# A fused two-block transformer kernel: the experts one period later, the gate projections inside the first attention, stacking units in turns

**Trace summary.** One profiled execution on the slowest core, in us unless ns is written; L12 is line 12 of the kernel. 1 busy time (PEld: TensorE's weight loads), 2 busy tenths in 40 slices (PEclk: granted clock), 3 DMA queues, 4 the chain that ended last, 5 costly groups with the idle time before them and its releaser, 6 DMA issues. The chain is left out here.

```text
span 3851.0 us, 59362 instructions
## 1 busy us (share of the span) xinstructions
PE 2910.8 (76%) x21376; PEld 1844.2 (48%) x21376; DVE 2275.3 (59%) x6242; ACT 1767.8 (46%) x3072; POOL 929.6 (24%) x896
## 2 busy tenths in 40 slices
PE   1777887877877877877777877777877777877775
PEld 0444555444555544555544555444555544555443
DVE  5456655556655556655556665556655556665544
ACT  0344444544444544544544544544544544544543
POOL 2122212222212222212222222222222222222221
PEclk9888888888988888988888998888998888998886
DMA  2111011111011111011111011111011111011110
GB/s 94 39 35 27 18 38 35 39 38 28 18 37 35 38 38 29 18 36 34 38 38 29 21 33 39 34 38 30 18 35 37 36 38 31 18 34 39 34 36 4
DMA packets 161979, 128.40 MB, mean 33 GB/s; under 512 B 30485, under 2 KB 160921, under 8 KB 161433
## 3 DMA queue, kind: packets, MB, share of 16 engines
q1 hardware_dynamic: 161688, 124.60, 13.0%
HBM read 18.85 MB, written 4.98 MB: 6 GB/s over the span
## 5 line engine op out<-in xcount | busy, mean ns | idle before, releaser
L1384 PE MATMUL work<-w_k,xh 128*128 128x512 f16 x1024 | 341.8, 419 | 103.4 <-DVE x L1297 103.4
L1444 PE MATMUL scores<-arena 128*128 128x256 f16 (+1 forms) x1024 | 270.7, 273 | 131.0 <-DMA arena<-arena 130.9
L1096 DVE COPY o_sb<-pv 128x260 f32<-128x260 f32 x256 | 107.9, 422 | 411.2 <-PE pv L1472 411.1
L757 ACT ACTIVATE probs<-scores 128x768 f32<-128x768 f32 x256 | 207.7, 811 | 301.5 <-PE scores L1446 301.5
L1452 PE MATMUL pv<-probs,vs 128*65 128x256 f32 x1024 | 321.6, 397 | 0.0
L625 POOL TENSOR_TENSOR arena<-arena,root_qk 128x1024 f32<-128x1024 f32 x128 | 239.7, 1906 | 262.8 <-DVE root_qk L961 262.8
L1445 PE MATMUL scores<-q,k 70*128 70x256 f16 (+3 forms) x1024 | 262.3, 275 | 0.0
L671 POOL TENSOR_TENSOR xf<-x 128x256 f32<-128x256 f32 x32 | 19.6, 613 | 1003.5 <-DVE x L1204 1003.5
L716 ACT ACTIVATE tanh_a<-work 128x512 f32<-128x512 f32 x160 | 95.6, 597 | 357.1 <-PE work L1384 357.1
L760 ACT ACTIVATE probs<-scores 128x768 f32<-128x768 f32 x256 | 207.8, 812 | 95.8 <-PE scores L1546 95.6
L1086 DVE SCALAR_TENSOR_TENSOR arena<-work,w_col,arena 128x256 f16<-128x256 f32 x256 | 112.0, 479 | 236.1 <-ACT arena L746 236.0
(11 more groups left out here) (311 smaller groups left out, 7535.3 us busy)
## 6 DMA issues: line engine op xcount, KB each, us to landing
arena<-arena SPq DMA_DIRECT2D x1024, 64.0 KB, 2.0
k<-arena SPq DMA_DIRECT2D x256, 64.0 KB, 2.0
q<-arena SPq DMA_DIRECT2D x256, 64.0 KB, 2.0
x_load<-in_L_attn_x SPq DMA_DIRECT2D x32, 128.0 KB, 2.3
x_keep<-in_L_attn_x SPq DMA_DIRECT2D x32, 128.0 KB, 2.2
out<-x_keep SPq DMA_DIRECT2D x32, 128.0 KB, 1.9
arena<-in_L_attn_kconv_w SPq DMA_DIRECT2D x1, 2048.0 KB
arena<-in_L_attn_vconv_w SPq DMA_DIRECT2D x1, 2048.0 KB
```

The source lines that it names most:

```text
L757: act.activation(probs[slot][:], src, ACT.Exp).then_inc(probs_ready[slot], 1)
L1384: last = pe.matmul(out_ap, lhs(a, j), rhs(b, j), start=start and n == 0, stop=n == total - 1)
L1444: pe.matmul(dst, k1[:, i, p, keys], q1[:, i, p, toks], start=True, stop=False)
```

**Timings so far.**

- measured, median of 3: 3850.29 us (3846.8 to 3863.63)
- the profiled execution: 3852.83 us, span 3851.0 us
- TensorE matmuls busy: 2910.8 us (76%)
- VectorE busy: 2275.3 us (59%)
- ScalarE busy: 1767.8 us (46%)
- GpSimd busy: 929.6 us (24%)
- mean granted TensorE clock: 0.876

**Task.**

```python
x = x + LN(attn_A(LN(x)))   # block A
x = x + LN(ffn(LN(x)))      # block B and the experts
# attn_A: 16 heads of 64
#   q = rms(x@Wq); k = rms(silu(conv4(x@Wk))); v = silu(conv4(x@Wv))
#   scores = q.k/8 + cum[t] - cum[s]    cum = cumsum(log_sigmoid(x@Wf + bf)), causal softmax
#   out = (rms(attn@v) * silu(x@Wg)) @ Wo
# ffn(x): h = rms(x); 16 heads of 8, q and k normalised, causal softmax, x += attn @ wo (first 32 channels 0)
#   xf = rms(x); weights = the best 2 of 4 by softmax(xf@gate)
#   o0 = gelu(xf@e0_up)@e0_down
#   o1 = (silu(xf@e1_w1) * (xf@e1_w2))@e1_down
#   o2 = gelu(gelu(gelu(xf@e2_l1)@e2_l2)@e2_l3)@e2_l4
#   o3 = gelu(gelu(xf@e3_down)@e3_up)@e3_out
#   x += weighted sum (first 32 channels 0)
```

**Change tried.** The experts become a fourth block, E, that runs one period after B, its layers set between the projections of the next sequence's keys and queries; there are then 35 periods instead of 34. The four gate projections move from the projections into the first attention, and the fourth value projection (`v11`) joins the other three after it. The queries get a turned tile of their own, in the space of the attention's output (`o_sb`), and the units are transposed, split and stacked in the order keys 0 and 1, queries 0 and 1, keys 2 and 3, queries 2 and 3. The low parts of the experts' GELU tiles are made by GpSimd instead of VectorE, and the 32-bit GELU tiles lie in the space of the attention's probabilities. The norm of queries and keys on GpSimd is done in two halves. The core of the diff ("..." marks what is left out; the rings' orders follow the stages):

```diff
--- before.py
+++ after.py
@@ -176,7 +180,8 @@
-        turned_hi, turned_lo = pair(region(3))
+        k_turned = pair(region(3))
+        q_turned = [channels(o_sb[:].rearrange("p t h d -> p t (h d)")[:, a, 0:C].bitcast(F16)) for a in range(2)]
         q1, k1 = by_parity(region(4)), by_parity(region(5))
@@ -218,7 +223,7 @@
-        gelu32 = [flow_b[:, 2 * i:2 * i + 2].rearrange("p a n -> p (a n)") for i in range(2)]
+        gelu32 = [pr[:].rearrange("p i t -> p (i t)")[:, 0:2 * T] for pr in probs]
         wo_raw = flow_b[:].rearrange("p a (b d) -> p (a b) d", d=D)
@@ -519,31 +516,36 @@
-            def stack_k(seg):
-                for u in range(4):
-                    stack_unit(seg, u, 0, k_stacked, (k1, k2), (), (), (k1,))
-            def stack_q(seg):
-                for u in range(4):
-                    stack_unit(seg, u, 4, q_stacked, (q2,), (q1,), (q1,), ())
+            def stack_k(seg, u):
+                stack_unit(seg, f"kT{u}", k_turned, u, k_stacked, (k1, k2), (), (), (k1,))
+            def stack_q(seg, u):
+                stack_unit(seg, f"qT{u}", q_turned, u, q_stacked, (q2,), (q1,), (q1,), ())
+            def stack(seg):
+                for units in ((0, 1), (2, 3)):
+                    for u in units:
+                        stack_k(seg, u)
+                    for u in units:
+                        stack_q(seg, u)
             def store(seg):
-                b = batch(seg, "B")
+                b = batch(seg, "E")
                 sp.wait_ge(out_ready.sem, seg.of(out_ready, 1))
...
-            run(sp, ("X", load_x), ("A", load_residual), ("A", stack_k), ("A", stack_q), ("X", move_cum), ("B", store))
+            run(sp, ("X", load_x), ("A", load_residual), ("A", stack), ("E", store), ("X", move_cum))
             sp.wait_ge(out_stored.sem, 16 * NB)
...
-        KG_UNITS = ["k00", "k01", "g00", "g01", "k10", "k11", "v11", "g10", "g11"]
-        V_UNITS = ["v00", "v01", "v10"]
-        LO_PARTS = ("e2a", "e3a", "e0", "e2b", "e2c", "e3b", "e1")
+        KG_UNITS = ["k00", "k01", "k10", "k11", "g00", "g01", "g10", "g11"]
+        V_UNITS = ["v00", "v01", "v10", "v11"]
+        LO_PARTS = ("e2a", "e3a", "e0", "e2b", "e3b", "e2c")
@@ -614,21 +616,21 @@
-            def norm_qk(seg):
+            def norm_qk(seg, half):
                 wait_used(pool, seg, ["q10", "q11"])
...
                 for n, (x_t, done) in enumerate(((ks, k_normed), (qs, q_normed))):
-                    for half in range(2):
-                        hh = slice(half * 8, half * 8 + 8)
-                        heads = x_t.rearrange("p t (h d) -> p t h d", d=DH)[:, :, hh, :]
-                        r = r_qk[:, n, :, hh].unsqueeze(3).broadcast_to([P, TT, H // 2, DH])
-                        pool.tensor_tensor(heads, heads, r, ALU.mult).then_inc(done.sem, 1)
+                    hh = slice(half * 8, half * 8 + 8)
+                    heads = x_t.rearrange("p t (h d) -> p t h d", d=DH)[:, :, hh, :]
+                    r = r_qk[:, n, :, hh].unsqueeze(3).broadcast_to([P, TT, H // 2, DH])
+                    pool.tensor_tensor(heads, heads, r, ALU.mult).then_inc(done.sem, 1)
...
                 if part == 0:
+                    pool.wait_ge(q_normed.sem, seg.of(q_normed, 2))
                     pool.wait_ge(*used(seg, "qT3"))
@@ -665,6 +669,14 @@
+            def gelu_lo(name, dst):
+                def stage(seg):
+                    n, cols = LO_PARTS.index(name), dst.shape[2] * T
+                    pool.wait_ge(*used(seg, name))
+                    pool.tensor_tensor(dst[:, 1].rearrange("p c t -> p (c t)"), gelu32[n % 2][:, 0:cols],
+                                       dst[:, 0].rearrange("p c t -> p (c t)"), ALU.subtract).then_inc(hid_lo.sem, 1)
+                return "E", stage
             def square_x2(seg):
@@ -681,10 +693,12 @@
-            run(pool, ("A", lambda s: square_k(s, 0)), ("X", rstd_a), ("B", norm_b), ("A", lambda s: square_k(s, 1)),
-                ("A", norm_qk), ("B", square_x2), ("A", lambda s: square_o(s, 0)), ("B", route),
-                ("A", lambda s: square_o(s, 1)), ("A", lambda s: square_o(s, 2)), ("A", norm_o),
-                ("A", rstd_o), ("A", rstd_b), ("B", rstd_f))
+            run(pool, ("A", lambda s: square_k(s, 0)), gelu_lo("e2a", h2a), gelu_lo("e3a", h3a), gelu_lo("e0", h0),
+                ("B", square_b), ("A", lambda s: square_k(s, 1)), ("B", norm_b), gelu_lo("e2b", h2b),
+                ("A", lambda s: norm_qk(s, 0)), gelu_lo("e3b", h3b), gelu_lo("e2c", h2c),
+                ("A", lambda s: norm_qk(s, 1)), ("X", rstd_a), ("E", rstd_f), ("B", square_x2), ("A", lambda s: square_o(s, 0)),
+                ("B", route), ("A", lambda s: square_o(s, 1)), ("A", lambda s: square_o(s, 2)), ("A", norm_o),
+                ("A", rstd_o), ("A", rstd_b))
@@ -733,9 +751,6 @@
                     bank, slot = filled(seg, f"{name}{u}")
-                    if name == "qT":
-                        act.wait_ge(k_stacked[u].sem, seg.of(k_stacked[u], 96))
                     if name != "qT":
@@ -752,6 +767,10 @@
                     act.wait_ge(probs_used[slot], n)
+                    if block == "B" and p == 0 and "E" in seg.offset:
+                        act.wait_ge(hid_lo.sem, seg.of(hid_lo, len(LO_PARTS)))
+                        act.wait_ge(e1_lo.sem, seg.of(e1_lo, 1))
                     if block == "A":
@@ -835,20 +854,25 @@
-            gelus = ("e2a", "e3a", "e0", "e2b", "e2c", "e3b")
+            gelus = ("e2a", "e3a", "e0", "e2b", "e3b", "e2c")
...
                 if n >= 2:
-                    act.wait_ge(hid_lo.sem, seg.of(hid_lo, LO_PARTS.index(gelus[n - 2]) + 1))
+                    act.wait_ge(hid_lo.sem, seg.of(hid_lo, n - 1))
+                else:
+                    act.wait_ge(probs_used[n], pair_ring.uses_before(seg, n))
                 act.activation(gelu32[n % 2][:, 0:cols], bank[:, 0:cols], ACT.Gelu).then_inc(hid_hi.sem, 1)
...
                 bank, slot = filled(seg, "e1a")
+                if "B" in seg.offset:
+                    act.wait_ge(qk_summed.sem, seg.at("B", qk_summed, 1))
                 act.activation(tanh_b[:], bank[:], ACT.Tanh, scale=0.5).then_inc(tanh_b_ready.sem, 1)
@@ -870,16 +894,18 @@
-            run(act, project_q("q00"), tanh_kg_of("k00"), ("B", copy_hT), project_q("q01"), tanh_kg_of("k01"),
-                tanh_kg_of("g00"), copy_qkv(0), tanh_kg_of("g01"), copy_qkv(1), ("B", keep),
-                tanh_kg_of("k10"), project_q("q10"), tanh_kg_of("k11"), project_q("q11"), ("B", fetch_exp), tanh_kg_of("v11"), tanh_kg_of("g10"),
-                tanh_kg_of("g11"), ("B", copy_pads), ("X", copy_xT),
-                attend_b(0, 1, 2, 3), turn("kT", (turned_hi, turned_lo), 0), attend_b(4), turn("kT", (turned_hi, turned_lo), 1), attend_b(5),
-                ("B", lambda s: copy_outT_b(s, 0)), turn("kT", (turned_hi, turned_lo), 2), attend_b(6), turn("kT", (turned_hi, turned_lo), 3),
-                ("X", gate), turn("qT", (turned_hi, turned_lo), 0), attend_b(7), turn("qT", (turned_hi, turned_lo), 1), ("B", lambda s: copy_outT_b(s, 1)),
-                turn("qT", (turned_hi, turned_lo), 2, 3), attend_a(0, 1), ("B", copy_aT), attend_a(2, 3, 4, 5), ("B", copy_xfT), attend_a(6, 7), ("B", route), gelu_of("e2a", h2a), attend_a(8),
-                gelu_of("e3a", h3a), gelu_of("e0", h0), gelu_of("e2b", h2b), v_unit(0), v_unit(1), ("B", tanh_e1),
-                v_unit(2), ("B", hi_e1), gelu_of("e2c", h2c), turn("yT", yT, 0, 1, 2, 3), gelu_of("e3b", h3b))
+            run(act, project_q("q00"), tanh_kg_of("k00"), gelu_of("e2a", h2a), project_q("q01"), tanh_kg_of("k01"),
+                ("B", copy_hT), gelu_of("e3a", h3a), gelu_of("e0", h0), tanh_kg_of("k10"), project_q("q10"),
+                copy_qkv(0), copy_qkv(1), gelu_of("e2b", h2b), tanh_kg_of("k11"), project_q("q11"), ("E", tanh_e1),
+                gelu_of("e3b", h3b), ("E", hi_e1), gelu_of("e2c", h2c), ("B", fetch_exp), ("B", copy_pads),
+                attend_b(0, 1), turn("kT", k_turned, 0), attend_b(2), turn("kT", k_turned, 1), attend_b(3),
+                turn("qT", q_turned, 0), attend_b(4), turn("qT", q_turned, 1), attend_b(5),
+                ("B", lambda s: copy_outT_b(s, 0)), turn("kT", k_turned, 2, 3), attend_b(6),
+                turn("qT", q_turned, 2), attend_b(7), turn("qT", q_turned, 3), ("B", lambda s: copy_outT_b(s, 1)),
+                attend_a(0, 1), ("B", keep), ("B", copy_aT), tanh_kg_of("g00"), attend_a(2), tanh_kg_of("g01"), attend_a(3),
+                tanh_kg_of("g10"), tanh_kg_of("g11"), attend_a(4), ("X", copy_xT), ("B", copy_xfT), attend_a(5),
+                ("X", gate), attend_a(6), ("B", route), attend_a(7), attend_a(8), v_unit(0), v_unit(1), v_unit(2),
+                v_unit(3), turn("yT", yT, 0, 1, 2, 3))
@@ -1281,11 +1296,13 @@
                 dve.wait_ge(*used(seg, "e1b"))
-                lo_part(seg, h1, tanh_b, (hid_hi.sem, seg.of(hid_hi, 5)))
+                dve.wait_ge(hid_hi.sem, seg.of(hid_hi, 6))
```

(114 more changed lines are left out.)

101 lines of the change are left out of this document (45 added, 56 removed), and 7 rows, old and new, of the table WORK.

**Forecast.** It took TensorE as busiest, yet waiting about 25 us of each 118 us period behind other engines' short chains. Sum: 280 + 103 + 45 - 90 - 65 - 15, about 260 us less: 3590 us, between 3410 and 3760.

**Effect.** The kernel now needs 8.2% more time.

The changed kernel takes 4170.89 us (4167.01 to 4173.45, 4 runs) against 3853.39 us, the median of the kernel before with one more run beside it; the ratio is 1.0821, with a 95% interval of 1.0793 to 1.0848.

The account below looks back on a forecast made before the run.

Parts of the forecast that it names:

- The first stack can start the attention earlier, 280 of 307 us removed: First attention: own query tile and units in turns remove 280 of 307 us of TensorE waits for query splits and first stack.
- The wait for the mix, 103 us, goes: Projections at a period's start: TensorE's 103.4 us wait for the experts' mix goes, because the mix moves away.
- The low parts on GpSimd cost 90 us: Second attention's first exponential waits for two low parts behind GpSimd's norm: some 6 us a period, half hidden, 90 us lost.
- the padded keys' bank: TensorE's wait for the padded keys, 68.2 us, was left as it is.
- The value projections alone hide the output norm: 65 us: Between attention and turned outputs, without experts, only value projections hide the output norm: 2 us more a period, 65 us lost.
- Fewer idle stretches return 45 us: Stack wait's stretch runs at granted clock 0.61; fewer idle stretches return about 1.5 us of matmul time a period, some 45 us.
- One more period costs 15 us: One added period, with experts alone, costs about 15 us.
- The strongest way to the other side: Low parts delay experts and VectorE's chains; TensorE waits 15 us a period before second attention: about 3930 us.

Follow-up runs that it names:

- e2b: Not a run but a name of code: the low part of the experts' GELU tile h2b, made on GpSimd behind norm_b in the changed kernel; TensorE waited 105 us.

**Why the prediction was wrong.**

It said 3590 us (3410 to 3760), 0.82 for faster; the kernel takes 4171 us.

**The main cause was never in the sum.** The changed kernel is 318 us slower because of one wait per period: ScalarE's copy of `x1` into `x_keep` waits for the store of the sequence before, and that store is issued last in SyncE's list, behind 48 stacking transfers. In the traced period the output is complete at 2133.6, the store is issued at 2154.9, the copy runs at 2157.0 after 15.5 us of waiting, and TensorE, which needs ScalarE's next copy (`aT`), stands for 13.8 us: 416 us over 31 periods. With the store put between the two halves of the stacks, and nothing else changed, the kernel took 3897.75 us; with the store left last and ScalarE's copy moved behind the first attention it took 3867.93 us. Both take the wait to nothing and bring back 273 and 303 us of the 318. The prediction's sum has no term for the store or for this copy: it put them at nothing, without a reason.

In the old order the store was issued at the end of the same period and the copy came in the next one, among the projections. The change moved both ends: the experts' end, and the store with it, came into the middle of the period, when SyncE is busy for 31 us with stacks, and `keep` went from the projections into the first attention. The prediction read the diff stage by stage for TensorE, VectorE and GpSimd, and did not follow the one list that moves data. The diff showed it: `("E", store)` behind `("A", stack)`, and `("B", keep)` ahead of `copy_aT`.

The Trainium skill, page "DMA: Bandwidth & Descriptors", section "Rules for kernel authors", advises to issue a transfer early and to "wait on its semaphore late". The two kernels above do one half each, and the trace agrees: 466 us of ScalarE's waiting become 5.7 us or none. The same page, section "Issuing engines are not separate DMA queues", calls the time to initiate a transfer usually small beside the transfer; here the measurement decides otherwise. A 64 KB transfer holds its place in the list for 0.60 us and lands 2.0 us after its issue, and they overlap: one starts every 0.64 us, at a DMA share of 0.42 to 0.44. So the list itself is what 48 of them wait in.

**"The first stack can start the attention earlier, 280 of 307 us removed": right as a mechanism, and given back.** With a query tile of their own and units in turns, the waits for the query splits and the first stack fell from 307 us to under 40 in the changed kernel. But the 48 transfers take the same 31 us. Once the store no longer hides it, the scores wait 118 us for the queries of the third of four units instead of 131 us for the first stack, so some 160 of the 280 us were left. Reordering what goes through a full queue moves a wait; it does not shorten the queue.

**"The wait for the mix, 103 us, goes": right.** TensorE waits 24 us in its place, for VectorE's product on the key projections. A wait of 44 us for the low part of X's transposed tile (10 before) came in the first attention, where that transposition now stands.

**"The low parts on GpSimd cost 90 us": the size was near, the place was not.** They were to stand behind the norm of queries and keys and hold up the second attention's first exponential. TensorE waited 26 us for those two, at the experts' last products, but 105 us for another one (`e2b`), which stands behind the norm of the second attention on GpSimd. Its high part is made at 2095.8, the low part starts at 2102.8:

```profile
2095.83 0.59 ACT L869 ACTIVATE hid<-pv 128x512 f16<-128x512 f32 x1
2102.76 1.20 POOL L676 TENSOR_TENSOR hid<-probs,hid 128x512 f16<-128x512 f32 x1
2104.01 1.48 PE L1620 MATMUL pv<-hid,e_l3T 128*128 128x256 f16 x12 [3.31 <-POOL hid L676]
```

With the low parts put back on VectorE and nothing else changed, the kernel took 4169.17 us, the same, and the wait had gone to the padded keys' bank, which the gated expert's product frees. That wait, which the prediction left at 68 us, was 185 us in the changed kernel and 285 us with the low parts on VectorE, because the product stood behind the root of the query and key norm. With the product ahead of the root but the low parts still on GpSimd, the kernel with the store between the stacks was 54 us slower, not faster (3951.7 against 3897.75 us). Only both together paid: 3793.01 us against 3867.93 us, both with the copy into `x_keep` moved. Two chains that join at one place must be shortened together, and the view of waits names only the one that ends last.

**"The value projections alone hide the output norm: 65 us".** This wait was absent (12 us) in the changed kernel, because VectorE delayed the attention's later copies instead: 169 us, 22 before. With two of those copies taken ahead of the gates' logarithm and the routing weights, that wait fell to 20 us, the one predicted rose from 12 to 133 us, nearly twice its predicted size, and the time moved by 9 us.

**"Fewer idle stretches return 45 us": most of it came, but not through the mean clock.** Matmul time fell by 31 us in the changed kernel and by 28 us with the stall removed by moving ScalarE's copy. The gain lies where the wait for the mix had been: the key projections' products with the high part of `x` took a mean of 419 ns before and 379 ns after, 37 us less for this group. Against that, the stall made a new idle stretch of 13.8 us: in the traced period TensorE is idle from 2144.2, and the granted clock is 0.50 from 2147 to 2163, so the work behind it starts at 1.2 GHz, not 2.4. The mean over the whole span, idle time included, was 0.873 against 0.876, and 0.902 with ScalarE's copy moved.

**"One more period costs 15 us": not seen at the end.** From TensorE's last transposition of `xf` to the end of the span, where only experts are left in both kernels, it is 27.7 us before and 24.7 us after. No run shows its cost apart.

**"The strongest way to the other side", low parts that hold up the experts, with 15 us of waiting a period before the second attention and 3930 us:** in part it happened, but it was not the cause of the loss. TensorE waits there 336 us in the changed kernel, 10.9 us a period. The low parts back on VectorE left the time where it was, within 2 us, and with only the store's wait removed the kernel took 3868 us. (By the prediction's own terms, 15 us a period in place of the 90 us give about 3965 us, not 3930.)

So the structure itself was worth about nothing: without the store's wait, 3868 us against 3855, and 278 us above the forecast. Two waits that the prediction left as they were are, together, 263 us longer than before: the padded keys' bank (184 us, 68 before) and the attention's copies (169 us, 22 before). Where the gain went is the sum of TensorE's waits outside the setup: 858 us before, 1207 us in the changed kernel, 890 us without the store's wait, 799 us with both chains shortened too. That last kernel is 1.6% faster than the one before (ratio 0.984, 0.9805 to 0.9874), small but clear of the noise. What stays open is how much the early experts alone are worth: no kernel was run with them in their old place and the rest changed.

**What to carry to other kernels.**

When stages move in a software pipeline, follow every buffer that a transfer reads or writes through the list of the engine that issues it, from the instant its data are ready to the instant it is issued, and ask who waits for it to land; a queue that is busy for a quarter of the period is a resource like any other. Keep an instruction that waits for a transfer off the engine lists that carry the main path, or put it where the transfer is long done. Before pricing a wait as removed, name the wait that ends next at the same place: here the waits for the padded keys' bank, the low parts and the attention's copies each handed most of their time to the next one when removed alone.

**What the runs showed of the hardware.**

GpSimd and VectorE can slow each other, by what runs beside what. This is the low part of the gated expert in the changed kernel, where it runs beside GpSimd's norm, with the step just before it, which runs beside the same norm but has one input in PSUM (us busy, mean ns):

```profile
L1295 DVE TENSOR_TENSOR tanh_b<-tanh_b,work 128x512 f32<-128x512 f32 x32 | 22.0, 687 | 3.7 <-DVE tanh_b L1291 0.5
L1300 DVE TENSOR_TENSOR hid<-tanh_b,hid 128x512 f16<-128x512 f32 x32 | 70.4, 2201 | 24.6 <-ACT hid L880 24.6
```

And this is the low part in the kernel with the copy into `x_keep` moved, the low parts on VectorE and the product ahead:

```profile
L1309 DVE TENSOR_TENSOR hid<-tanh_b,hid 128x512 f16<-128x512 f32 x32 | 21.9, 684 | 1.5 <-ACT hid L881 1.5
```

The same subtraction takes 2201 or 684 ns. GpSimd loses too: its norm's operations took 1899 ns in the changed kernel and 2078 ns in this one. The Trainium skill, page "SBUF — State Buffer", section "SBUF: two separate sides", says that the two engines share a pair of ports under an exclusive lock held for a whole instruction, when VectorE has two SBUF inputs and GpSimd reads SBUF; the subtraction has two such inputs, the step before it one, and the 1.5 us it loses is below GpSimd's operation of 1.9 us, so the trace agrees. Also not expected: the low parts took 1248 ns on GpSimd, against 1093 ns for its squares of the same number of elements, from which they had been priced.
